# Five of the shared expert's sixteen groups run behind the two expert-order phases

## The chip, the cores and the metric

One core of a Trainium2 chip runs the whole program. The metric is device time in microseconds (us) of one execution; the kernel before takes 1400.27 us as the median of three runs (1399.1 to 1401.64). Engines are PE (TensorE), DVE (VectorE), ACT (ScalarE), POOL (GpSimd) and SP (SyncE, here a DMA queue).

## The reference

Input is `L0_attn_encodings`, 8 sequences of 512 tokens of 256 values, so 4096 tokens. A causal attention block with residual and layer norm comes first; the change leaves it alone. Then the mixture of experts:

```python
probs = softmax(gelu(xf @ router_w1 + router_b1) @ router_w2 + router_b2)
topk_p, topk_i = top_k(probs, 2); topk_p = topk_p / sum(topk_p)
v, integrated = 0, xf
for _ in range(2):
    ctx = concat([integrated, v])
    shared_ctrl = gelu(ctx @ shared_w1 + shared_b1) @ shared_w2 + shared_b2
    x_sh, v_sh = _inl(shared_ctrl, integrated, v, mu)
    ctrl = the same with the weights of each token's two experts of eight
    x_r, v_r = _inl(ctrl, integrated, v, mu), weighted by topk_p, summed over the two
    halt = sigmoid(gelu(integrated @ halt_w1 + halt_b1) @ halt_w2 + halt_b2)
    integrated += halt * (sw * x_sh + (1 - sw) * x_r - integrated)
    v += halt * (sw * v_sh + (1 - sw) * v_r - v)
refined = gelu(integrated @ refine_w1 + refine_b1) @ refine_w2 + refine_b2
x = layernorm(xf + (xf + integration_weight * refined))

def _inl(ctrl, xs, vs, mu):          # a, b, g = the three thirds of ctrl
    v_next = sigmoid(a) * vs - softplus(b) * (xs - mu)
    return xs + 0.1 * sigmoid(g) * v_next, v_next
```

## The kernel before, in words

All of the change is in `experts`. Tokens are in 8 groups of 4 tiles of 128. The state is in SBUF, `xs` (x less mu) and `vs` (v). Work on controls comes in units, numbered over the whole program; two units' buffers (`ct`, `rb`, by the parity of the number) are in flight. There are four kinds:

- S1, the shared expert of iteration one, by group (`W_S1`, units 0 to 7). Its hidden rows (`hl_all`, in the `xg` buffer) are made in the routing stage ahead of it. PE does `control`, ACT `tanhs` and `logs`, DVE `absolute`, `product`, `first_velocity` and `add_shared1`.
- B, iteration one in expert order, 18 quads of 4 tiles (units 8 to 25). POOL has scattered the tokens' rows to `xs_dram` by expert; SP loads a quad's rows (`load_rows`, ring of 5 in `xg`) and stores its results (`store_results`) to `rs1_dram`. PE turns the rows, ACT casts the turned rows, DVE takes the low parts (`lows`), PE makes the hidden, ACT does its gelu and DVE its low part.
- S2, the shared expert of iteration two by group (units 26 to 33), with the halt gate. Ahead of it DVE must fold in iteration one's routed results: POOL gathers two rows a token from `rs1_dram` (`gather1`, ring `CBS` of 6 tiles in `xg`), and `combine1(g)` adds them to the state of a group. SP then stores the group's state to `xv_dram`.
- D, iteration two in expert order (units 34 to 51). POOL gathers the rows of a quad from `xv_dram` (`gather_state`, ring `D_RING`), results go to `rs2_dram`, and behind it `gather2` and `combine2(g)` fold them in ahead of the refine stage.

Each engine runs its units in the same software pipeline, in iteration n: DVE does `product` of n-1, `hidden` of n+1, `turned` (lows) of n+2, then for B `relus` and `absolute` of n and the last product of n-1; in S2 the velocity and the addition of n-1, `absolute` of n and `combine1(n+3)`; PE does the hidden of n+1, the turn of n+2 and `control` of n; ACT the gelu of n+1, the casts of n+2, `tanhs` and `logs` of n. `ew_done` counts finished units, and a unit's result buffer comes free with its store (`rs_stored`) or addition (`acc_done`). POOL starts `gather1` when all of B is done and stored (`ew_done` at `W_S2`), `gather_state(3)` when all of S2 is done (`W_D`), and `gather2` when all of D is (`EWS`). Behind D, DVE prepares the bias rows of the refine stage, then alternates `combine2`, `refine_low`, `take` (the residual) and the layer norm.

## Time and profile before

| | us |
|---|---|
| median of three runs | 1400.27 (1399.1 to 1401.64) |
| the profiled execution | 1396.11 |
| its span, first to last instruction | 1394.3 |
| busy PE / DVE / ACT / POOL | 973.2 / 969.2 / 855.7 / 461.9 |
| mean granted clock of TensorE | 0.836 of 2.4 GHz |

Attention and normalization take the first 580 us or so. Of the rest, routing runs to 654, S1 to 726, B to 892, the fold-in with S2 from there to 1062, D to 1261, and the fold-in with the refine stage to the end. In the rows below times are microseconds from the span's start; L2135 is line 2135 of the kernel; `<-` in brackets names what ended the idle time of the engine before an instruction. The clock is in parts of full speed.

### The profile page before, as it was taken

The numbers are of one execution on the slowest core, as the hardware profiler recorded it, in microseconds if no ns is written. First come the engines' busy times: TensorE is split into PE (matmuls) and PEld (weight loads), VectorE is DVE, ScalarE is ACT, GpSimd is POOL, SyncE is SP. The second block draws the span as 40 slices with busy tenths as digits, with TensorE's granted clock in tenths as the row PEclk, the third lists the DMA queues.
The fourth block names the chain that finished last, engine by engine and source line by source line (L and its number), as shares of the span: only waits on it lengthen the run. The fifth ranks groups of instructions, "written<-read, shape, count | busy, mean of one in ns | idle before, by whom it ended". The sixth has DMA issues, their size and how long they took to land.

```text
span 1394.3 us, 20700 instructions
## 1 busy us (share of the span) xinstructions
PE 973.2 (70%) x6481; PEld 560.3 (40%) x6481; DVE 969.2 (70%) x2488; ACT 855.7 (61%) x1188; POOL 461.9 (33%) x494
## 2 busy tenths in 40 slices
PE   8386776868776775666327767178787888862996
PEld 5032333424242333332115545044455666541664
DVE  3964655565656523696877999549987998984885
ACT  4053544545354452544757989447787999991797
POOL 0121323222322222987600000275434433105750
PEclk9567988889797886866558788679998999995999
DMA  4202121211302104823222555486443544315552
GB/s 134 84 31 77 35 74 55 68 49 60 92 31 62 29 31 132 201 85 129 93 65 76 191 187 172 164 281 218 151 122 104 170 145 143 92 48 164 147 164 76
DMA packets 114000, 154.46 MB, mean 111 GB/s; under 512 B 19456, under 2 KB 89563, under 8 KB 113767
## 3 DMA queue, kind: packets, MB, share of 16 engines
q1 hardware_dynamic: 96490, 99.49, 22.8%
q0 software_dynamic: 17408, 53.64, 12.6%
q8 instruction: 60, 0.98, 0.3%
q14 instruction: 42, 0.34, 0.1%
HBM read 87.53 MB, written 65.22 MB: 110 GB/s over the span
## 4 chain that ended last, share of the span: by engine, by line
DVE 18%; ACT 15%; PE 14%; issue 7%; POOL 4%; DMA 3%; SPq 1%; ACTq 0%; POOLq 0%; DVEq 0%
PE exp_ps L2135 4%; ACT ct L1534 3%; ACT ct L1545 2%; DVE state L1960 2%; DVE rb L1876 2%; DVE rb L1874 2%; POOL xg L1391 2%; PE exp_ps L2113 2%; ACT L1546 2%; DMA rs_dram<-rb 2%; ACT e_xT L1458 1%; DVE ct L1852 1%; POOL xg L1424 1%; DVE rb L1894 1%; ACT ct L1523 1%
## 5 line engine op out<-in xcount | busy, mean ns | idle before, releaser
L594 DVE CUSTOM_DVE_ANT_0 masked<-att_ps,mask_q 128x256 bf16<-128x256 f32 (+3 forms) x512 | 220.8, 487 | 165.5 <-PE att_ps L751 163.7
L528 ACT ACTIVATE probs<-att_ps 128x1024 f32<-128x1024 f32 x160 | 161.4, 1032 | 200.0 <-PE att_ps L756 199.2
L435 POOL TENSOR_SCALAR_AFFINE_SELECT probs<-probs 128x256 f32<-128x256 f32 (+2 forms) x160 | 82.9, 547 | 332.2 <-ACT probs L528 332.2
L1391 POOL DMA_INDIRECT xg<-rs_dram,pos x64 | 71.5, 1117 | 238.3 <-DMA rs_dram<-rb 206.8
L2113 PE MATMUL exp_ps<-e_ident,state 128*128 128x128 f32 x400 | 62.4, 308 | 103.0 <-DVE state L1960 31.8
L2135 PE MATMUL exp_ps<-w_top,h_hl 128*128 (+2 forms) x280 | 85.9, 370 | 63.3 <-issue 31.5
L751 PE MATMUL att_ps<-k_stack,q_stack 48*128 48x256 f16 (+3 forms) x512 | 74.6, 352 | 74.3 <-DVE row_max L594 46.4
L2252 PE MATMUL exp_ps<-e_xT,w 128*128 128x128 f16 x432 | 103.3, 240 | 29.3 <-DVE e_xT L1667 26.0
L826 PE MATMUL att_ps<-probs,values 128*32 128x512 f32 (+3 forms) x1024 | 105.6, 568 | 5.5 <-DVE attn L628 5.3
L2254 PE MATMUL exp_ps<-e_xT,w 128*128 128x128 f16 x432 | 103.5, 240 | 0.0
L2253 PE MATMUL exp_ps<-e_xT,w 128*128 128x128 f16 x432 | 100.6, 234 | 0.0
L2113 PEld LDWEIGHTS exp_ps<-e_ident,state 128*128 128x128 f32 x400 | 51.3, 158 | 117.0 <-issue 49.7
L1534 ACT ACTIVATE ct<-exp_ps 128x768 f32<-128x768 f32 x104 | 86.6, 833 | 9.4 <-PE exp_ps L2135 7.4
L756 PE MATMUL att_ps<-q_stack,k_stack 50*128 50x256 f16 (+3 forms) x512 | 69.7, 334 | 30.2 <-DVE res L636 17.2
L1458 ACT CAST e_xT<-exp_ps 128x512 f16<-128x512 f32 x124 | 65.7, 609 | 32.1 <-PE exp_ps L2113 32.1
L2135 PE MATMUL exp_ps<-w_low,h_h 128*128 (+2 forms) x280 | 85.0, 367 | 0.0
L1667 DVE TENSOR_TENSOR e_xT<-exp_ps,e_xT 128x512 f16<-128x512 f32 x124 | 78.6, 684 | 7.9 <-ACT e_xT L1458 6.8
L1874 DVE TENSOR_TENSOR rb<-rb,ct 128x1024 f32<-128x1024 f32 x52 | 63.6, 1223 | 23.3 <-ACT ct L1545 21.9
L1375 POOL DMA_INDIRECT xs_dram<-state,pos x64 | 71.4, 1115 | 19.9 <-issue 18.6
L2135 PEld LDWEIGHTS exp_ps<-w_top,h_hl 128*128 128x128 f16 x280 | 27.4, 102 | 110.3 <-issue 92.5
L751 PEld LDWEIGHTS att_ps<-k_stack,q_stack 48*128 48x128 f16 x512 | 23.4, 99 | 116.8 <-issue 54.5
L1545 ACT ACTIVATE ct<-ct,half 128x1024 f32<-128x1024 f32 x52 | 59.7, 1149 | 13.9 <-DVE ct L1852 12.9
(290 smaller groups left out, 2566.3 us busy)
## 6 DMA issues: line engine op xcount, KB each, us to landing
rs_dram<-rb SPq DMA_DIRECT2D x18, 1024.0 KB, 4.5
xg<-xs_dram SPq DMA_DIRECT2D x72, 130.0 KB, 2.1
rs_dram<-rb SPq DMA_DIRECT2D x18, 512.0 KB, 2.9
parts_dram<-parts SPq DMA_DIRECT2D x32, 256.0 KB, 2.5
xv_dram<-state SPq DMA_DIRECT2D x16, 512.0 KB, 4.4
q_stack<-parts_dram SPq DMA_DIRECT2D x96, 64.0 KB, 2.3
k_stack<-parts_dram SPq DMA_DIRECT2D x96, 64.0 KB, 2.3
x_in<-in_L_attn_encodings SPq DMA_DIRECT2D x8, 512.0 KB, 4.3
```

Source lines behind the costliest of these rows:

```text
L528: nc.scalar.activation(probs[:, quad % 2, 2 * wave:2 * wave + 2, :], src, ACT.Exp).then_inc(free, 1)
L594: return v.tensor_tensor_reduce(masked[:, bank, cols], ps[:, MAXIMA + bank, cols], mask_q[:, TOK - n:], 1.0, LOWEST, ALU.add, ALU.max, row ...
L751: return t_.matmul(out, stacked(q_stack, s, a, STACK, pair, slice(i * P, (i + 1) * P)), stacked(k_stack, s, a, STACK, pair, slice(0, (i + ...
L826: last = t_.matmul(ps[VW * j:VW * (j + 1), OUTPUTS, i * P:TOK], values[b % 2][:, i, h, :], probs[:, g % 2, bank, cols], start=(i == 0), st ...
L1391: g_.indirect_dma_start(cb1(t)[:, k, :], None, rs1_dram, IndirectOffsetOnAxis(pos[:, 2 * t + k:2 * t + k + 1], 0)).then_inc(cb_full[t % CB ...
L1534: last = s.activation(ct[:, par, i, :], raw, ACT.Tanh, scale=0.5)
L1874: v.tensor_tensor(m, m, b, ALU.subtract).then_inc(dve_step, 1)
L2113: last = t_.transpose(dst[:, t * P:(t + 1) * P], tiles(t), ident[:])
L2135: last = t_.matmul(dst[:, a - parts[0][0]:z - parts[0][0]], stationary, moving[:, ds(w_at + a, z - a)], start=(j == 0), stop=(j == 1))
L2252: t_.matmul(o, hi, xT[:, 0, c, tok], start=(c == 0), stop=False)
L2253: t_.matmul(o, hi, xT[:, 1, c, tok], start=False, stop=False)
L2254: t_.matmul(o, lo, xT[:, 0, c, tok], start=False, stop=False)
```

## The change

Only the order of units changes, and what hangs on their numbers: 5 groups of S1, the 18 quads of B, the last 3 groups of S1; then 6 groups of S2, the 18 quads of D, the last 2 groups of S2. The list `UNITS` replaces the four bounds; `uses`, waits and ring fills follow it. The hidden rows of the three late S1 groups move from `xg` to the unused part of `vs` (`shared_h`), with a memset of 64 partitions each in the routing stage and one wait of ACT for the weights' split that is read from there. Gathers start when B (or D) is done and stored, not when the last unit is. `combine1(0)` and `combine1(1)` come in the pipeline iterations of the late S1 groups, `combine1(2)` ahead of the loop of S2, then two a unit. `gather_state(3)` waits for group 3 of S2; `D_RING` is 5 and `CB2S` 18, since groups 6 and 7 of `vs` stay in use. `combine2(0)` comes between the updates of the two late S2 groups. Buffers of the refine stage (`x1b`, `iw`, bias rows) move into `w1`. DVE waits for the scatters of groups 5 to 7 before it rewrites `pos`.

```diff
-        CBS, CB2S = 6, 24
-        B_RING, D_RING = 5, 7
+        CBS, CB2S = 6, 18
+        B_RING, D_RING = 5, 5
...
+        def shared_h(g):
+
+            if g < EARLY_1:
+                return hl_all[:, 2 * g, :], hl_all[:, 2 * g + 1, :]
+            late = view(vs_flat.bitcast(F16), 2 * g * NT * D, 2, TOK)
+            return late[:, 0, :], late[:, 1, :]
...
-        iw = ct_flat[:, 4096:4096 + D]
-        rf_b2 = ct_flat[:, 4096 + D:4096 + 2 * D]
-        bias_rows = ct_flat.bitcast(F16)[:, 2 * (4096 + 2 * D):2 * (4096 + 2 * D) + D]
-        bias_part = ct_flat.bitcast(F16)[:, 2 * (4096 + 2 * D) + D:2 * (4096 + 2 * D) + 2 * D]
-        bias_acc = ct_flat[:, 4096 + 3 * D:4096 + 4 * D]
+        w1_16 = w1[:].rearrange("p a c e r h -> p (a c e r h)")
+        w1_words = w1_16.bitcast(F32)
+        x1b = [view(w1_words, 1024 * i, NT, D) for i in range(2)]
+        iw = w1_words[:, 2048:2048 + D]
+        rf_b2 = w1_words[:, 2048 + D:2048 + 2 * D]
+        bias_acc = w1_words[:, 2048 + 2 * D:2048 + 3 * D]
+        bias_rows = w1_16[:, 2 * (2048 + 3 * D):2 * (2048 + 3 * D) + D]
...
-        W_S1, W_B, W_S2, W_D = 0, GROUPS, GROUPS + QUADS, 2 * GROUPS + QUADS
-        EWS = 2 * GROUPS + 2 * QUADS
+        EARLY_1, EARLY_2 = 5, 6
+        UNITS = ([("S1", g) for g in range(EARLY_1)] + [("B", q) for q in range(QUADS)]
+                 + [("S1", g) for g in range(EARLY_1, GROUPS)]
+                 + [("S2", g) for g in range(EARLY_2)] + [("D", q) for q in range(QUADS)]
+                 + [("S2", g) for g in range(EARLY_2, GROUPS)])
+        AT = {unit: n for n, unit in enumerate(UNITS)}
+        W_B, W_S2 = AT["B", 0], AT["S2", 0]
+        B_END, D_END = AT["B", QUADS - 1] + 1, AT["D", QUADS - 1] + 1
...
+        def hiddens_before(n):
+
+            kind, i = UNITS[n]
+            return i if kind == "S1" else GROUPS + i if kind == "B" else n
...
-            for i in range(2):
-                sync.wait_ge(rs_stored[i], 16 * stores_before(EWS, i))
+            sync.wait_ge(ew_done, D_END)
...
             pool.wait_ge(pos_ready, GROUPS + 1)
-            pool.wait_ge(ew_done, W_S2)
+            pool.wait_ge(ew_done, B_END)
             for i in range(2):
-                pool.wait_ge(rs_stored[i], 16 * stores_before(W_S2, i))
+                pool.wait_ge(rs_stored[i], 16 * stores_before(B_END, i))
...
                     pool.wait_ge(comb_done, TILES)
                 if q == 3:
-                    pool.wait_ge(ew_done, W_D)
+                    pool.wait_ge(ew_done, AT["S2", GROUPS // 2 - 1] + 1)
                 if q >= D_RING:
-                    pool.wait_ge(ew_done, W_D + q - D_RING + 1)
...
-            pool.wait_ge(ew_done, EWS)
+            pool.wait_ge(ew_done, D_END)
             for i in range(2):
-                pool.wait_ge(rs_stored[i], 16 * stores_before(EWS, i))
+                pool.wait_ge(rs_stored[i], 16 * stores_before(D_END, i))
...
+                if g == EARLY_1:
+                    act.wait_ge(w2_ready, 1)
+                gelu_hidden(AT["S1", g], f"rs{g}", shared_h(g)[0], True)
                 if g == 0:
...
+                if g >= EARLY_1:
+                    v.memset(shared_h(g)[1][HID:P, :], 1.0)
...
+            def product1(n):
+                product(n, xg_it1(index(n))[:, :, 0:D] if is_kind(n, "B") else tokens(index(n)))
+
+            def update1(n):
+                first_velocity(n)
+                if is_shared(n):
+                    add_shared1(index(n))
...
+            for n in range(W_B):
+                absolute(n)
+                if n:
+                    product1(n - 1)
+                    update1(n - 1)
+            product1(W_B - 1)
+            update1(W_B - 1)
+            for g in range(EARLY_1, GROUPS):
+                dve.wait_ge(pairs_moved[g], 16 * 2 * NT)
+            v.tensor_copy(pos[:], pos_f[:]).then_inc(pos_ready, 1)
+
+            turned1(0)
+            hidden1(0)
+            turned1(1)
+            for n in range(W_B, W_S2):
+                if n > W_B:
+                    product1(n - 1)
+                if is_kind(n + 1, "B"):
+                    hidden1(index(n + 1))
+                if is_kind(n + 2, "B"):
+                    turned1(index(n + 2))
+                if is_kind(n, "B"):
+                    relus(n)
+                absolute(n)
+                if n > W_B:
+                    update1(n - 1)
+                if n > B_END:
...
-                    velocity(n, vs[:, g * NT:(g + 1) * NT, :])
...
+                    velocity(n, vs[:, g * NT:(g + 1) * NT, :], n + 1 if n >= D_END and n + 1 < EWS else None)
...
+            for g in range(COMBINED, 1):
+                combine1(g)
             turned2(W_S2)
-            combine1(1)
+            for g in range(max(COMBINED, 1), 2):
+                combine1(g)
             hidden2(W_S2)
             turned2(W_S2 + 1)
-            combine1(2)
+            for g in range(max(COMBINED, 2), 3):
+                combine1(g)
             for n in range(W_S2, EWS):
...
-                if n <= W_D:
+                if n <= AT["D", 0]:
                     absolute(n)
-                if n + 3 < W_D:
-                    combine1(n + 3 - W_S2)
+                for g in range(3 + 2 * (n - W_S2), min(GROUPS, 5 + 2 * (n - W_S2))):
+                    combine1(g)
+                if n > D_END:
+                    combine2(n - D_END - 1)
...
-            combine2(0)
+            for g in range(EWS - D_END - 1, 1):
+                combine2(g)
             lows("e", 0, KC)
-            combine2(1)
+            for g in range(max(EWS - D_END - 1, 1), 2):
+                combine2(g)
```

## Rows read from the trace of the kernel before

**Rows 1.** Windows: PE, PEld, DVE, ACT, POOL busy, then clock, DMA share, GB/s.

```profile
core 0: us, PE busy (x) PEld busy (x) DVE busy (x) ACT busy (x) POOL busy (x), PEclk, DMA share, GB/s
746.41:891.77 145.36, 95.59 (x668) 64.29 (x666) 132.54 (x182) 128.99 (x148) 0.00 (x0) 0.84 0.52 171
891.77:934.56 42.79, 19.98 (x72) 12.20 (x72) 18.12 (x28) 8.40 (x14) 29.17 (x29) 0.67 0.74 239
1079.80:1247.00 167.20, 140.44 (x1213) 100.16 (x1211) 150.16 (x177) 162.53 (x252) 49.26 (x46) 1.00 0.41 124
```

**Rows 2.** Timeline of DVE, S1: start us, us, engine line operation.

```profile
686.79 1.22 DVE L1874 TENSOR_TENSOR rb<-rb,ct 128x1024 f32<-128x1024 f32 x1
...
695.48 1.22 DVE L1874 TENSOR_TENSOR rb<-rb,ct 128x1024 f32<-128x1024 f32 x1
...
725.66 0.19 DVE L1921 CAST pos<-pos_f 128x64 uint32<-128x64 f32 x1
```

**Rows 3.** Timeline of SP, PE and DVE, loads and turns at B's start.

```profile
693.23 26.61 SPq L1249 DMA_DIRECT2D xg<-xs_dram  x20
...
732.38 1.94 PE L2113 MATMUL exp_ps<-e_ident,xg 128*128 128x128 f32 x8 [1.97 <-issue]
...
735.58 0.16 DVE L1924 TENSOR_SCALAR ids<-xg 128x4 uint32<-128x4 uint32 x1
```

**Rows 4.** Source view of L1249, the row loads.

```profile
DMA to landing us min/median/max: 1.9/2.1/4.6
```

**Rows 5.** Timeline of DVE and POOL, end of B.

```profile
886.71 1.22 DVE L1894 SCALAR_TENSOR_TENSOR rb<-ct,rb 128x1024 f32<-128x1024 f32 x1
...
896.86 0.99 POOL L1391 DMA_INDIRECT xg<-rs_dram,pos  x1 [206.76 <-DMA rs_dram<-rb]
```

**Rows 6.** Chain that ended last, store of B's last quad: start us, us, what.

```profile
891.77 4.26 DMA rs_dram<-rb
```

**Rows 7.** Timeline of DVE, first pause.

```profile
921.24 2.08 DVE L1960 SCALAR_TENSOR_TENSOR state<-xg,nwx,state 128x512 f32<-128x512 f32 x3 [0.72 <-DMA xg<-rs_dram,pos]
...
925.00 0.36 DVE L1673 COPY h_h<-h_hl 64x512 f16<-64x512 f16 x1 [1.68 <-ACT h_hl L1480]
...
941.15 0.69 DVE L1852 TENSOR_SCALAR ct<-ct 128x1024 uint32<-128x1024 uint32 x1 [5.28 <-ACT ct L1534]
```

**Rows 8.** Timeline of POOL and DVE, S2.

```profile
960.26 1.22 POOL L1391 DMA_INDIRECT xg<-rs_dram,pos  x1 [4.88 <-DVE state L1960]
...
1005.11 5.38 DVE L1960 SCALAR_TENSOR_TENSOR state<-xg,nwx,state 128x512 f32<-128x512 f32 x8
```

**Rows 9.** Source view of L1391, gathers: ns min/median/max, first and last start.

```profile
L1391 POOL DMA_INDIRECT xg<-rs_dram,pos x64: 942/956/5002, 896.9 to 999.0; - x64
```

**Rows 10.** Timeline of POOL, gather of D's quad 3.

```profile
1060.03 0.95 POOL L1410 DMA_INDIRECT state<-xv_dram,ids  x1 [27.67 <-DVE rb L1889]
```

**Rows 11.** Timeline of DVE, first products of D's quads 0, 1 and 2.

```profile
1063.57 1.23 DVE L1874 TENSOR_TENSOR rb<-rb,ct 128x1024 f32<-128x1024 f32 x1 [1.22 <-ACT ct L1545]
...
1079.80 1.23 DVE L1874 TENSOR_TENSOR rb<-rb,ct 128x1024 f32<-128x1024 f32 x1 [0.72 <-ACT ct L1545]
...
1090.97 1.22 DVE L1874 TENSOR_TENSOR rb<-rb,ct 128x1024 f32<-128x1024 f32 x1 [0.91 <-ACT ct L1545]
```

**Rows 12.** Timeline of ACT, the logarithms of D's quads 15 and 17.

```profile
1235.67 1.15 ACT L1545 ACTIVATE ct<-ct,half 128x1024 f32<-128x1024 f32 x1
...
1253.48 1.15 ACT L1545 ACTIVATE ct<-ct,half 128x1024 f32<-128x1024 f32 x1
```

**Rows 13.** Timeline of DVE, behind D.

```profile
1269.45 0.43 DVE L2066 SCALAR_TENSOR_TENSOR ct<-ct 128x256 f32<-128x256 f32 x1 [8.54 <-DMA ct<-in_L_ffn_refine_b]
...
1276.61 3.25 DVE L2036 SCALAR_TENSOR_TENSOR state<-xg,nwx,state 128x256 f32<-128x256 f32 x8 [2.78 <-DMA xg<-rs_dram,pos]
...
1281.76 1.49 DVE L1667 TENSOR_TENSOR e_xT<-exp_ps,e_xT 128x512 f16<-128x512 f32 x2 [1.90 <-ACT e_xT L1458]
...
1297.96 3.25 DVE L2036 SCALAR_TENSOR_TENSOR state<-state,nwx 128x256 f32<-128x256 f32 x8 [3.32 <-DMA state<-rs_dram,pos]
...
1301.13 1.22 DVE L2050 TENSOR_TENSOR rb<-exp_ps,rb 128x1024 f32<-128x1024 f32 x1
```

More of the change, by code:

```diff
@@ L1931, in hidden1 @@
             def hidden1(q):
-                n = W_B + q
-                hidden(n, f"bh{q}", h_hl[:, n % 2], h_h1[:, n % 2])
-            turned1(0)
-            hidden1(0)
-            turned1(1)
-            for q in range(QUADS):
-                if q:
-                    product(W_B + q - 1, xg_it1(q - 1)[:, :, 0:D])
-                if q + 1 < QUADS:
-                    hidden1(q + 1)
-                if q + 2 < QUADS:
-                    turned1(q + 2)
-                relus(W_B + q)
-                absolute(W_B + q)
-                if q:
-                    first_velocity(W_B + q - 1)
-            product(W_S2 - 1, xg_it1(QUADS - 1)[:, :, 0:D])
-            first_velocity(W_S2 - 1)
+                n = AT["B", q]
+                hidden(f"bh{q}", h_hl[:, n % 2], h_h1[:, n % 2])
             def combine1(g):
@@ L1962, in combine1 @@
                                                    ALU.add).then_inc(dve_step if k == 0 else comb_done, 1)
+            for n in range(W_B):
+                absolute(n)
[23 more added lines that the diff above has]
+                if n > B_END:
+                    combine1(n - B_END - 1)
+            product1(W_S2 - 1)
+            update1(W_S2 - 1)
+            COMBINED = W_S2 - B_END - 1
             def halts(g):
@@ L2336, in _ @@
                         at = stage_hidden(n + 1, es)
-                    if W_S2 <= n + 1 < W_D and n + 1 < end:
-                        halt_logits(n + 1 - W_S2)
                     if n + 2 < end:
                         turn_stage(n + 2)
-                    es = control(n, h_hl[:, n % 2], h_h1[:, n % 2], here, quad_of(n + 2) if n + 2 < end else None)
+                    es = control(n, *both_h(n), here, quad_of(n + 2) if n + 2 < end else None)
             pe.wait_ge(rf_in, 16 * 3)
```

176 lines of the change are left out of this document (86 added, 90 removed).

## The prediction, made before the changed kernel ran

> **What bounds the kernel now.** I read the windows by stage first. In the expert-order phase of iteration one (B, 18 quads) DVE is busy 132.5 of 145.4 us; in that of iteration two (D, 18 quads) ACT 162.5 of 167.2 us. In the pause behind B, DVE works 18.1 of 42.8 us, PE 20.0, ACT 8.4, while POOL issues gathers without a break [rows 1]. So there are busy phases with one full engine, and a pause behind each of the two, where everything hangs on one chain: last quad, its store, then gathers by POOL. The timelines of DVE, ACT and POOL, read next, give the order of the links. The change puts work of the full engines (three shared groups of iteration one, two of iteration two) into the pauses. What matters is how much of it fits in before the gathered rows are there, and what it makes late in DVE's queue. All clock times below are the old trace's.
>
> **1. Front.** DVE's period in the first shared stage is 695.48 - 686.79 = 8.69 us, and the stage ends at 725.66 [rows 2]. Three groups fewer end it at 725.66 - 26.07 = 699.6. But then B's first quad waits for its rows: SP issues the 20 row loads from 693.23 on, 26.61 / 20 = 1.33 us each [rows 3] (what holds it back is POOL's scatters, which don't move), landing after 2.1 us [rows 4]: quad 0 is there at 693.2 + 5.3 + 2.1 = 700.6. Turn, casts and lows of a quad take 735.58 - 732.38 = 3.2 us [rows 3], so its lows end at 703.9. Before, they ended 1.3 us behind 725.66, at 727.0. B moves by **-23.1** instead of -26.1; the rows of quads 1 to 4 follow every 5.3 us and a quad needs 8, so they aren't late. The three added memsets of 64x512 lie in this wait of 4 us; the like-sized copy behind a quad's gelu takes 0.36 [rows 7], so some 1 us together, which would cost that much if the rows were early. DVE's new wait for the scatters' landing has only quad 0's lows behind it, which need the rows anyway. B's 18 quads keep their order and their work.
>
> **2. End of B.** In its loop DVE does the absolute of the next unit ahead of the last product of a quad. Behind the last quad there is now a next unit, group 5, and ACT's relu for it goes into the result buffer of quad 16, so it waits until that is stored: 886.71 + 1.22 = 887.9 [rows 5], and 4.26 for a store [rows 6], 892.2. Relu, tanh, absolute and last product (some 0.6, 1.0, 0.7, 1.2) end the last quad at 895.7 instead of 891.8. POOL's first gather moves from 896.86 [rows 5] to 900.8, **+4.0**.
>
> **3. First pause.** DVE does group 5 (done 906.1), then waits for combine 0, whose last rows land some 13 us behind the first gather: done at 915.7. Group 6 follows, to 922.7. Combine 1 ended at 921.24 + 2.08 = 923.3, 26.5 behind the first gather [rows 5, 7], so now at 927.3; group 7 takes 6.4, to 933.6. All three groups are in. But DVE's part of iteration two's first group is queued behind them, at 933.6 instead of 925.00. From it to that group's absolute there is a chain of PE, ACT and DVE, 941.15 - 925.00 = 16.15 [rows 7], so the absolute comes at 949.7: **+8.6**, the 4.0 of step 2 in it.
>
> **4. To the last combine.** Before, five combines stand in five iterations, from 941.15 [rows 7] to 1005.11 + 5.3 = 1010.4 [rows 8]: 69.3 us, 15.8 an iteration. Now there are two in each of two iterations and one in the third: 69.3 - 2 x 15.8 + 2 x 5.3 = 48.3. To that come waits: the ring holds 6 tiles and a double combine eats 8, so the last two are issued (2.6 us a tile) while DVE works; by hand 1.4 us in the first, 1.3 in the second: 51.0, **-18.4**. POOL waits 4.88 us on the ring now [rows 8], so it has room, but 16 gathers of 1.31 are 21 us in an iteration of 23.
>
> **5. Start of D.** Quad 3's gather waits for the whole shared stage of iteration two: POOL stands 27.67 us and starts at 1060.03 [rows 10]. The first two products of D are 1079.80 - 1063.57 = 16.2 us apart, the next two 11.2 [rows 11]. It will wait for group 3 alone, which is done before POOL comes to it: **-5.0**. The shorter ring (5 for 7) leaves a gather two iterations, 22 us, for 5.3 of issue and 4 of landing; cover for it would be gone only at twice that latency. The turns of D's first quads stand as far behind the last combine as before, so nothing new is late there.
>
> **6. Tail.** D's last two iterations now carry the turns and hiddens of groups 6 and 7 on ACT: 11.2 + 12.4 (an estimate: a D iteration and one with the router's gelu and logits) in place of 1253.48 - 1235.67 = 17.8 [rows 12], **+5.8**; and the last quad's final product stands behind the absolute of group 6, which waits for four tanhs, +3.1. The last quad ends at 1269.8 instead of 1269.45 - 8.54 = 1260.9, and the gathers start 8.9 later. DVE then: group 6 to 1280.2, a wait for combine 0 until 1276.61 + 8.9 = 1285.5, combine to 1288.7, group 7 to 1297.0. The bias rows, done until now in the pause (1269.45 to 1273.8), come behind it: 1301.3. Lows of refine 0 end at 1302.6 (before 1283.2), its hidden chain takes 10.1 from there, lows and combine 2 another 4.5: first take at 1317.2 instead of 1301.13 [rows 13], +16.1. And the wait of 3.32 for gathers at 1297.96 [rows 13], in which ACT got ahead with refine 1, is gone: +2. Together **+18.1**. Behind it runs ACT's steady period, with gathers two groups ahead, as before.
>
> **Sum:** -23.1 + 8.6 - 18.4 - 5.0 + 18.1 = -19.8, some -20 us. The profiled execution took 1396.1 (span 1394.3 and 1.8 around it), 4.2 under the median of the three, 1400.3. So some 1376 for such an execution, and **1380** for the median.
>
> Two prices have far ends. A gather issues in 956 ns by the median and 5002 at the longest [rows 9], and the long one falls where DVE runs without a gap. One such in each stretch where POOL sets the pace would cost 4 us; in steps 3 and 4 together 0 to 10. I take 0 to 1, since 64 of them took 71.5 us, 1.1 each, most beside busy combines. Step 6 adds waits of different engines end to end; if groups 6 and 7 overlap better, it is +10 rather than +18.
>
> **Rivals.** (a) *POOL slows beside DVE.* The gathers of the first pause now run beside 19 us of group work. If half of them lengthen as the worst did, up to 10 us are lost: 1390. For it speaks the 5.00; against it that mean of 1.1. The Trainium skill (SBUF — State Buffer, "SBUF: two separate sides") says that a DVE operation in a two-port mode keeps GpSimd from writing DMA descriptors until it ends; by that rule each absolute and each scaling of a group could hold a gather back for its own length, which speaks against putting them here. The trace shows long gathers only now and then.
> (b) *The chains are shorter than walked*, in steps 3 and 6: 8 us more gained, 1372.
> (c) *Slower: D loses its clock.* D's PE runs at a granted 1.00 and is busy 140 of 167 us, 9.4 a quad; the pause had 0.67 [rows 1]. At 0.67 the 9.4 become 14, and with its waits for ACT an iteration some 16 instead of 11.2, 5 us a quad. The shared stage ahead of D is shorter now and has denser waits. It decides from the fourth quad on (4 x 5 = 20); with ten quads so, -20 + 50: 1430. Against: in the old D the clock was back at 1.00 right behind the stall at its start.
> (d) *It fills nothing:* waits for stores and rows take the place of all that is moved, both pauses grow by what was put in: about 1400.
>
> **Chances.** Forecast 0.58, (a) 0.17, (b) 0.15, (c) 0.05, (d) 0.05. The forecast's own range is 1374 to 1387, since the walk has some 40 links; (a) and (b) widen it to 1370 to 1392, with 0.15 left out. A measurement of this kernel tells about 0.2% (2.8 us) from no change. Faster 0.90, same 0.04, slower 0.06.
>
> **What would show it.** Right: first product of B near 746.4 - 23.1 = 723.3; its last quad done near 872.7; one DVE wait of some 4 us ahead of combine 0 and one of 5 ahead of the shared groups' last product; the last combine of iteration one's results ending near 977; D's first two products 11 apart; the first take near 1279. Wrong: a DVE wait of over 5 us for quad 0's rows (step 1), DVE waits for gathers of over 12 us in the first pause and double combines (a), a granted clock under 0.9 in D (c). The prediction as a whole falls if one of the new places in DVE's queue waits for an engine that I walked as early.

## The result, and the profile after

The changed kernel takes 1393.33 us (median of 20 executions, 1388.2 to 1401.1) against 1400.74 (20 executions, 1397.9 to 1405.7) for the one before: ratio 0.9946, 95% interval 0.9932 to 0.9959. It is faster by 7.4 us where 20 were forecast, and it lies 1.3 us outside the range.

The two profiled executions are closer to each other than the medians, 1392.72 (span 1390.6) against 1396.11 (span 1394.3). One reason is ahead of anything the change touches: GpSimd's first scatter starts at 586.08 in the trace of before and at 590.66 in the trace after.

The timeline of POOL, before:

```profile
586.08 1.20 POOL L1375 DMA_INDIRECT xs_dram<-state,pos  x1 [0.70 <-POOL tile_no L1367]
```

The timeline of POOL after: the first scatter, the first gather of iteration one's results, the two stops at the ring, the first gather of iteration two's results. Columns are start, length, engine, line, operation and, in brackets, the idle time before it and what ended it.

```profile
590.66 1.20 POOL L1406 DMA_INDIRECT xs_dram<-state,pos  x1 [0.70 <-POOL tile_no L1398]
...
883.89 0.99 POOL L1422 DMA_INDIRECT xg<-rs_dram,pos  x1 [188.70 <-DMA rs_dram<-rb]
...
939.19 1.21 POOL L1422 DMA_INDIRECT xg<-rs_dram,pos  x1 [5.70 <-DVE state L1973]
...
964.63 1.21 POOL L1422 DMA_INDIRECT xg<-rs_dram,pos  x1 [4.89 <-DVE state L1973]
...
1251.48 1.48 POOL L1455 DMA_INDIRECT xg<-rs_dram,pos  x1 [54.66 <-DMA rs_dram<-rb]
```

So I compare stretches, not clock times. A number called "moved" below is already free of that 4.58 us.

The windows of after, for the same three stretches as [rows 1] (phase B with its last quad, the pause, the regular part of phase D):

```profile
core 0: us, PE busy (x) PEld busy (x) DVE busy (x) ACT busy (x) POOL busy (x), PEclk, DMA share, GB/s
726.24:878.72 152.48, 105.42 (x684) 67.92 (x682) 132.91 (x183) 133.72 (x154) 0.00 (x0) 0.80 0.49 163
878.72:925.17 46.45, 21.82 (x68) 11.50 (x66) 37.87 (x64) 22.02 (x28) 32.44 (x30) 0.69 0.73 225
1057.62:1225.40 167.78, 144.34 (x1230) 102.95 (x1229) 148.88 (x176) 163.24 (x256) 54.98 (x52) 1.00 0.43 130
```

The pause is now filled: DVE works 37.9 of 46.5 us there, where it worked 18.1 of 42.8 [rows 1]. Phase D keeps its granted clock of 1.00. Both aims are met, and still little time is gained. The timeline of DVE after, at the places that the prediction walked, tells where it went:

```profile
726.24 1.23 DVE L1908 TENSOR_TENSOR rb<-rb,ct 128x1024 f32<-128x1024 f32 x1 [1.22 <-ACT ct L1578]
...
870.97 1.23 DVE L1908 TENSOR_TENSOR rb<-rb,ct 128x1024 f32<-128x1024 f32 x1
...
876.89 0.69 DVE L1886 TENSOR_SCALAR ct<-ct 128x1024 uint32<-128x1024 uint32 x1 [3.44 <-ACT ct L1556]
...
877.50 1.22 DVE L1928 SCALAR_TENSOR_TENSOR rb<-ct,rb 128x1024 f32<-128x1024 f32 x1
...
918.57 0.28 DVE L1705 COPY h_h<-h_hl 64x512 f16<-64x512 f16 x1
...
929.71 0.28 DVE L1705 COPY h_h<-h_hl 64x512 f16<-64x512 f16 x1 [4.54 <-ACT h_hl L1511]
...
936.24 0.69 DVE L1886 TENSOR_SCALAR ct<-ct 128x1024 uint32<-128x1024 uint32 x1 [5.15 <-ACT ct L1567]
...
949.34 2.08 DVE L1973 SCALAR_TENSOR_TENSOR state<-xg,nwx,state 128x512 f32<-128x512 f32 x3 [3.80 <-DMA xg<-rs_dram,pos]
...
961.68 0.69 DVE L1886 TENSOR_SCALAR ct<-ct 128x1024 uint32<-128x1024 uint32 x1 [0.87 <-ACT ct L1567]
...
974.60 2.08 DVE L1973 SCALAR_TENSOR_TENSOR state<-xg,nwx,state 128x512 f32<-128x512 f32 x3 [3.52 <-DMA xg<-rs_dram,pos]
...
987.36 0.69 DVE L1886 TENSOR_SCALAR ct<-ct 128x1024 uint32<-128x1024 uint32 x1 [1.30 <-ACT ct L1567]
...
987.97 5.38 DVE L1973 SCALAR_TENSOR_TENSOR state<-xg,nwx,state 128x512 f32<-128x512 f32 x8
...
1057.62 1.23 DVE L1908 TENSOR_TENSOR rb<-rb,ct 128x1024 f32<-128x1024 f32 x1 [0.91 <-ACT ct L1578]
...
1237.91 1.22 DVE L1908 TENSOR_TENSOR rb<-rb,ct 128x1024 f32<-128x1024 f32 x1 [0.91 <-ACT ct L1578]
...
1264.27 3.25 DVE L2059 SCALAR_TENSOR_TENSOR state<-xg,nwx,state 128x256 f32<-128x256 f32 x8 [5.66 <-DMA xg<-rs_dram,pos]
...
1275.61 0.42 DVE L2116 SCALAR_TENSOR_TENSOR w<-w 128x256 f32<-128x256 f32 x1
...
1295.98 1.22 DVE L2100 TENSOR_TENSOR rb<-exp_ps,w 128x1024 f32<-128x1024 f32 x1 [0.49 <-PE exp_ps L2422]
```

They answer to [rows 5, 7, 8, 11 and 13]. Taken as stretches between the same operations in both traces:

| stretch | before | after | moved | forecast |
|---|---|---|---|---|
| to B's first product, 746.41 and 726.24 | | | -24.8 | -23.1 |
| B's first product to its last (888.01 and 870.97) | 141.6 | 144.7 | +3.1 | 0 |
| to the first gather | 8.9 | 12.9 | +4.1 | +4.0 |
| to the absolute of S2-0 | 44.3 | 52.4 | +8.1 | +4.6 |
| to the end of the last combine (1010.4 and 993.3) | 69.3 | 57.1 | -12.2 | -18.4 |
| to the product of D's quad 1 | 69.4 | 64.3 | -5.1 | -5.0 |
| to that of quad 15 (1236.85 and 1214.54) | 157.1 | 156.9 | -0.1 | 0 |
| to the first take | 64.3 | 81.4 | +17.2 | +18.1 with the next row |
| to the end | 93.2 | 94.6 | +1.5 | |
| sum | | | -8.2 | -19.8 |

The sum of -8.2, from one execution of each, is near the medians' -7.4. The missing 11.6 us stand in three rows: +3.1 inside phase B, +3.5 in the first pause, +6.2 in the combines. The front gave 1.7 more than forecast, and the start of D and the tail came out within a microsecond.

Read in the fence above what ended the waits. From the absolute of S2-0 at 936.24 to the last combine there are two waits for gathered tiles, 3.80 us at 949.34 and 3.52 at 974.60, both for the rows of the eighth and last tile of a pair of combines, and three for ScalarE, 5.15, 0.87 and 1.30. The first of the two waits can be followed through. DVE frees the first tile of the ring, and GpSimd goes on at 939.19. The four gathers of the last two tiles are issued by 944.4, and the last rows are there at 949.34: 10.2 us in all. DVE had only 6.4 us of work left at 939.19 and waited for the rest. The source view of the gathers after, as in [rows 9]:

```profile
L1422 POOL DMA_INDIRECT xg<-rs_dram,pos x64: 942/998/2157, 883.9 to 979.1; - x64
```

Their longest is 2.2 us now, not 5.0, and 64 of them take 66.9 us, fewer than the 71.5 of before. Taken together, the gathers did not slow beside a busy DVE, and the four ahead of the first wait took 1.02 to 1.21 us each. GpSimd even stood still, 5.70 and 4.89 us, waiting until DVE freed a tile of the ring. The Trainium skill (SBUF — State Buffer, "SBUF: two separate sides") says that DVE in a two-port mode keeps GpSimd from writing descriptors. This trace doesn't settle whether that price was paid anywhere: the gather at 902.00, beside DVE's absolute of 902.06, took 0.95 us, no more than the median of before, while a few took longer, 2.16 us at the most (at 911.89). In sum it is small, as the 66.9 us show.

### The profile page after: what moved, and what is told of

It is laid out like the page before. It is cut to its first block, busy times and chain, and to the rows that moved or that the text cites. A ratio compares the mean times of both kernels' runs of the same rounds, so it can differ in the third digit from the quotient of the medians.

```text
span 1390.6 us, 20706 instructions
## 1 busy us (share of the span) xinstructions
PE 971.5 (70%) x6481; PEld 558.3 (40%) x6481; DVE 970.5 (70%) x2491; ACT 854.6 (61%) x1188; POOL 459.4 (33%) x494
## 4 chain that ended last, share of the span: by engine, by line
DVE 16%; ACT 15%; PE 15%; issue 7%; DMA 4%; POOL 2%; SPq 1%; ACTq 0%; POOLq 0%; DVEq 0%
PE exp_ps L2187 4%; ACT ct L1567 3%; ACT ct L1578 2%; PE exp_ps L2165 2%; ACT L1579 2%; ACT e_xT L1489 2%; DVE state L1973 1%; DMA rs_dram<-rb 1%; DVE rb L1910 1%; DMA xg<-rs_dram,pos 1%; DVE rb L1908 1%; PE exp_ps L2406 1%; PE exp_ps L2408 1%; PE exp_ps L2407 1%; POOL xg L1422 1%
## 5 line engine op out<-in xcount | busy, mean ns | idle before, releaser
L1422 POOL DMA_INDIRECT xg<-rs_dram,pos x64 | 66.9, 1046 | 217.9 <-DMA rs_dram<-rb 188.7
L2165 PE MATMUL exp_ps<-e_ident,state 128*128 128x128 f32 x352 | 53.8, 302 | 84.2 <-DVE gates L2012 28.5
L756 PE MATMUL att_ps<-q_stack,k_stack 50*128 50x256 f16 (+3 forms) x512 | 69.7, 334 | 30.1 <-DVE res L636 17.2
L1441 POOL DMA_INDIRECT xg<-xv_dram,ids x48 | 51.7, 1077 | 108.0 <-DVE rb L1923 77.7
L2165 PEld LDWEIGHTS exp_ps<-e_ident,state 128*128 128x128 f32 x352 | 44.4, 156 | 96.8 <-issue 33.6
L1578 ACT ACTIVATE ct<-ct,half 128x1024 f32<-128x1024 f32 x52 | 59.7, 1149 | 24.2 <-DVE ct L1886 23.4
L2165 PE MATMUL exp_ps<-e_ident,xg 128*128 128x128 f32 x336 | 51.8, 307 | 29.7 <-issue 21.5
```

The source lines that it names most:

```text
L1578: s.activation(b, b, ACT.Ln, scale=0.5, bias=half[:, 0:1]).then_inc(ln_done, 1)
L2165: last = t_.transpose(dst[:, t * P:(t + 1) * P], tiles(t), ident[:])
```

## Experiments

Each was run beside the kernel before on the same chip, in three rounds on three chips, and all ratios are to the kernel before of the same round. "Against the change" below is the difference between such a ratio and the 0.9946 above. Each has an interval of 0.13 to 0.26% to either side, so a difference of two is uncertain by 3 to 4.5 us. Three theories stand behind them: that each half of the change brings what the prediction's terms say; that the pairs of combines cost what the halves bring; and that further places in DVE's queue and in the ring of rows, each of some microseconds, hold back the rest.

### Which half brings what

Both halves are set by one line:

```diff
-        EARLY_1, EARLY_2 = 5, 6
+        EARLY_1, EARLY_2 = 5, 8        # first half only; 8, 6: second only; 8, 8: neither; 6, 6: two late
```

**First half only.** 

> The first half of the change alone: three late groups of iteration one, all eight groups of iteration two ahead of phase D (the doubled combines, the rings and the places of the tail's buffers as in the change). Theory A, terms as the profile of the changed kernel shows them: against the changed kernel two more S2 units of 13.5 us stand ahead of phase D (+27.0) and the tail gives back 18.6, so about 8 us slower than the changed kernel, 1401 us, no different from the kernel before (ratio 0.998 to 1.004). Theory B, terms as the prediction had them (-14.5 for the front and the first pause, -23.4 for steps 4 and 5, +27.0 for the two units): -11 us, 1390 us (ratio 0.992). B's two-beat of 7.9 and 9.4 to 10.3 us per pair of quads stays if it comes from the odd number of units ahead of phase B.

Measured: 1400.02, ratio 0.9992 (0.9976 to 1.0009).

**Second half only.** 

> The second half alone: all eight groups of iteration one ahead of phase B, two late groups of iteration two. Theory A (terms of the profile after: the first half was worth -24.8 in front, +3.1 in phase B, +12.1 in the end of B and the first pause, together -9.5): about 9.5 us slower than the changed kernel, 1403 us, ratio to the kernel before 1.000 to 1.003. Theory B (terms of the prediction: -18.4 - 5.0 + 18.1): -5 us, 1395 us, ratio 0.996. Phase B, with eight units ahead of it, should take 141.6 us from its first product to its last if the three extra microseconds came with the odd number, and about 144.7 if they came with the clock of the run.

Measured: 1402.39, ratio 1.0007 (0.9992 to 1.0022). B's first product to its last took 141.9 us.

**Neither.** 

> No late group at all; what is left of the change is the combines of iteration one in pairs behind the first S2 units, the shorter rings of phase D and the gathers, quad 3's earlier gather and the moved buffers of the tail. Theory A: +9.5 (no first half) and +8.4 (two more units of 13.5 ahead of phase D, the tail's 18.6 saved) on the changed kernel, 1411 us, about 10 us slower than the kernel before: the pairing alone loses time, through the two waits of 3.8 and 3.5 us for gathers in the pairs. Theory B: -18.4 - 5.0 + 27.0 = +4 us, 1404 us. If neither: 1400, and the pairing is free.

Measured: 1412.02, ratio 1.0067 (1.004 to 1.0093), slower than before. B took 142.3 us.

What is left when no group is late, the combines in pairs, the shorter rings and the moved buffers, is called the frame below. With the changed kernel these are a table of two by two. In us of 1400.7, against the kernel before: neither half +9.4, the first alone -1.1, the second alone +1.0, both -7.6. So the first half is worth 10.5 us and the second 8.4, each counted from that +9.4, and together they bring 17.0, nearly their sum. Either half alone only pays for what the frame of the change costs, which is why each looks like nothing. Theory A, whose terms come from the profile after, is within 1 us in all three. Theory B, the prediction's terms, is 10, 7 and 8 us too low: about the same error three times, so most of it sits in what all three have in common, the frame.

The trace with neither half says what the frame costs. The timeline of DVE in its two pairs of combines:

```profile
955.59 0.75 DVE L1973 SCALAR_TENSOR_TENSOR state<-xg,nwx,state 128x512 f32<-128x512 f32 x1 [1.76 <-DMA xg<-rs_dram,pos]
...
959.78 2.08 DVE L1973 SCALAR_TENSOR_TENSOR state<-xg,nwx,state 128x512 f32<-128x512 f32 x3 [3.44 <-DMA xg<-rs_dram,pos]
...
985.79 2.08 DVE L1973 SCALAR_TENSOR_TENSOR state<-xg,nwx,state 128x512 f32<-128x512 f32 x3 [3.87 <-DMA xg<-rs_dram,pos]
```

From S2-0's absolute to D's first product it takes 138.2 us there and 122.4 before. Of the 15.8 more, 9.3 are waits for gathered tiles (the three above and one of 0.27), where the kernel before has none. A second part is that an iteration doesn't shrink by what is taken out of it: the two that lost their combine of 5.3 us took 12.8 and 12.5 us, where they had taken 15.3 and 16.3, so only 6.3 of 10.6 us came back. The earlier gather of quad 3 gives 4.5 us back between D's first two products. The shorter rings show nothing: D's quads 1 to 15 take 157.0 us in both traces, and the first take comes 46.8 us behind D's last product against 46.5. The moved buffers could account for 1.7 us at the most, behind the first take. So nearly all of the frame's cost stands in the pairs. All stretches of this trace together are 14 us longer than before, where the medians say 9.4; single executions differ by as much.

**Two late groups of iteration one.** 

> The change with two late groups of iteration one in place of three. The front gives back one group (+8.7 us), and the end of phase B loses one shared unit with the combine behind it (12.5 us between the last two products there), but that combine (6.5 us of VectorE) then has to go into the first pause. Theory A (the pause is filled by its waits for ScalarE and for gathers, so the combine fits in it only in part): 0 to +3 us on the changed kernel, 1393 to 1396. Rival (the three units overfill the pause): 2 to 4 us faster than the changed kernel, 1390. Six units ahead of phase B is even: its 18 quads take 141.6 us from first to last product if the parity made them longer, about 144.7 if it did not.

Measured: 1396.8, ratio 0.9962 (0.9946 to 0.9979), 2 us slower than the change, less than the uncertainty. That fits theory A and speaks against the rival. The third late group is worth little, though it frees 8.7 us in front. B's length here was 143.1 us, between the two values named, so parity alone doesn't explain it.

### The pairs of combines

One combine of each pair goes ahead of the last unit's update:

```diff
+                pair = range(3 + 2 * (n - W_S2), min(GROUPS, 5 + 2 * (n - W_S2)))
+                for g in pair[0:1]:
+                    combine1(g)
                 if n > W_S2:
                     update2(n - 1)
                 if n <= AT["D", 0]:
                     absolute(n)
-                for g in range(3 + 2 * (n - W_S2), min(GROUPS, 5 + 2 * (n - W_S2))):
+                for g in pair[1:2]:
                     combine1(g)
```

> The change with each pair of combines taken apart: the first of a pair ahead of the last group's update and of the absolute value, the second behind it. Theory A (step 4 lost its time to the pair itself: VectorE frees six ring tiles only while it combines, and waited 3.8 and 3.5 us for the pair's last gathers, and 5.2 us for ScalarE ahead of the first pair): the waits for gathers inside the pairs go below 1.5 us and the 5.2 us are filled, 5 to 9 us faster than the changed kernel, 1385 to 1389. Rival B (GpSimd's gathers are the limit, two of 1.05 us a tile whatever the order): the waits only move, within 2 us of the changed kernel, 1392 to 1394. Rival C (the combine ahead of the update delays the ends that TensorE and ScalarE wait for): slower by up to 5 us.

Measured: 1386.51, ratio 0.9896 (0.9876 to 0.9915), 7 us faster than the change. But the profiled execution, at 1394.68, was the slowest of its six, and in its trace the waits had only moved (the two longest are 3.08 and 3.46 us). The median spoke for theory A, the profile for rival B. So it ran again, with the ring of rows enlarged (below) in both versions:

> The pairs of combines taken apart, with six quads of rows in phase B's ring, so that the ring's effect is out of the comparison (against the changed kernel with six quads alone, ratio 0.9913 to the kernel before). Theory A (taking the pairs apart gains by itself, as the median of that run said, 5 us): ratio 0.986 to 0.988, and phase D's first product less than 172 us behind phase B's last. Rival B (the waits for gathers only move from the pair's end into it, as the profile of that run said: 3.1 and 3.5 us instead of 3.8 and 3.5, and 174.6 against 175.5 us between those two products): ratio 0.990 to 0.992.

Measured: 1382.63, ratio 0.9881 (0.9862 to 0.9901), 4.5 us faster than the larger ring alone (0.9913), which is about the uncertainty of that difference. The stretch speaks more clearly: from B's last product to D's first it took 170.1 us against 175.8. The timeline of DVE, pairs apart and larger ring, from the first absolute of S2 to its last combine:

```profile
927.81 0.69 DVE L1886 TENSOR_SCALAR ct<-ct 128x1024 uint32<-128x1024 uint32 x1
...
930.39 2.08 DVE L1973 SCALAR_TENSOR_TENSOR state<-xg,nwx,state 128x512 f32<-128x512 f32 x3 [1.23 <-DMA xg<-rs_dram,pos]
...
934.91 0.75 DVE L1973 SCALAR_TENSOR_TENSOR state<-xg,nwx,state 128x512 f32<-128x512 f32 x1 [2.44 <-DMA xg<-rs_dram,pos]
...
936.38 2.07 DVE L1973 SCALAR_TENSOR_TENSOR state<-xg,nwx,state 128x512 f32<-128x512 f32 x3 [0.72 <-DMA xg<-rs_dram,pos]
...
946.09 0.75 DVE L1973 SCALAR_TENSOR_TENSOR state<-xg,nwx,state 128x512 f32<-128x512 f32 x1 [1.24 <-DMA xg<-rs_dram,pos]
...
947.40 2.08 DVE L1973 SCALAR_TENSOR_TENSOR state<-xg,nwx,state 128x512 f32<-128x512 f32 x3 [0.56 <-DMA xg<-rs_dram,pos]
...
968.94 2.08 DVE L1973 SCALAR_TENSOR_TENSOR state<-xg,nwx,state 128x512 f32<-128x512 f32 x3 [0.69 <-DMA xg<-rs_dram,pos]
```

Theory A has the sign and the size, but only half of its reason holds. The six waits for gathers in this kernel's S2 (1.23, 2.44, 0.72, 1.24, 0.56 and 0.69) still sum to 6.9 us, where the larger ring alone had 4.36 and 4.34: they were spread more than removed, as rival B says. What went is the 7.0 us of waits for ScalarE ahead of the three absolutes (5.15, 0.87, 0.98 there): a combine now stands in front of them, and in this stretch none is left. In the kernel before, with one combine an iteration, the same stretch held no wait for gathers at all; GpSimd refilled the ring behind each combine, [rows 8]. So the two pairs cost 7.3 to 9.3 us of waits for gathers in the traces (7.3 in the changed kernel, 8.7 with the larger ring, 9.3 with neither half), and their order a further part that can be had back.

The other way is fewer pairs:

```diff
-                for g in range(3 + 2 * (n - W_S2), min(GROUPS, 5 + 2 * (n - W_S2))):
+                for g in [[3, 4], [5], [6], [7], []][min(n - W_S2, 4)]:
                     combine1(g)
```

> The change with the five last combines of iteration one as 2, 1, 1, 1 behind S2-0 to S2-3 in place of 2, 2, 1. Theory A (the pair is costly but phase D's first rows need the last combine, and TensorE takes their transposes ahead of S2-4's control): VectorE saves one pair's waits and 6 us to the S2-3 product, but the last combine ends at about 1001, rows land 12.6 us behind it, S2-4's control then stalls, and phase D's first product comes 0 to 8 us later than in the changed kernel: 1393 to 1401. Rival B (there is slack between the last combine and D's rows): 3 to 6 us faster, 1387 to 1390.

Measured: 1396.13, ratio 0.9979 (0.9962 to 0.9997), 4.6 us slower than the change. Theory A. The timelines of DVE, POOL and PE in this kernel:

```profile
990.91 5.38 DVE L1973 SCALAR_TENSOR_TENSOR state<-xg,nwx,state 128x512 f32<-128x512 f32 x8
...
1010.95 0.69 DVE L1699 TENSOR_TENSOR e_xT<-exp_ps,e_xT 128x512 f16<-128x512 f32 x1 [10.91 <-ACT e_xT L1489]
```

```profile
1001.62 0.95 POOL L1441 DMA_INDIRECT xg<-xv_dram,ids  x1 [17.40 <-DMA xv_dram<-state]
```

```profile
1009.18 3.67 PE L2165 MATMUL exp_ps<-e_ident,xg 128*128 128x128 f32 x16 [13.38 <-DMA xg<-xv_dram,ids]
```

The last combine ends at 990.91 + 5.38 = 996.3; the rows for D's first quad are asked for at 1001.62 and turned at 1009.18. TensorE takes these turns ahead of S2-4's control and stood 13.38 us, and DVE 10.91. From B's last product to D's first it took 178.5 us against 175.5. The pairs are the price of having only six groups ahead of D: in the changed kernel the last combine stands two iterations ahead of the first turn, here one, and one is too little.

### One late group of iteration two

With seven groups ahead of D only two combines stand in one iteration, one ahead of the absolute and one behind it, and the rest come singly:

```diff
-        EARLY_1, EARLY_2 = 5, 6
+        EARLY_1, EARLY_2 = 5, 7
...
+                for g in {0: [3]}.get(n - W_S2, []):
+                    combine1(g)
                 if n > W_S2:
                     update2(n - 1)
                 if n <= AT["D", 0]:
                     absolute(n)
-                for g in range(3 + 2 * (n - W_S2), min(GROUPS, 5 + 2 * (n - W_S2))):
+                for g in {0: [4], 1: [5], 2: [6], 3: [7]}.get(n - W_S2, []):
                     combine1(g)
```

> One late group of iteration two in place of two, with the combines as 2, 1, 1, 1 and the first of them ahead of S2-0's absolute value. One more S2 unit of 13.5 us ahead of phase D, one fewer behind it (the two cost 18.6 us in the changed kernel, e1 against the changed kernel gives 27.0 - 18.6), and enough units behind the last combine that no control stalls. Theory A (the second late group costs 10 to 12 us in the tail, as much as it saves ahead): 4 to 9 us faster than the changed kernel, 1385 to 1390. Rival B (a late group always costs the tail 9.3 us and saves 13.5, so two beat one): 0 to 2 us slower than the same order with two late groups, 1388 to 1394.

Measured: 1379.16, ratio 0.9853 (0.9831 to 0.9874), 13 us faster than the change, more than any theory gave. The timeline of DVE in its tail (last product of D, start of the bias rows, the first combine of iteration two, the first take):

```profile
1233.33 1.23 DVE L1908 TENSOR_TENSOR rb<-rb,ct 128x1024 f32<-128x1024 f32 x1 [0.91 <-ACT ct L1578]
...
1250.23 0.42 DVE L2118 SCALAR_TENSOR_TENSOR w<-w 128x256 f32<-128x256 f32 x1
...
1257.10 3.25 DVE L2059 SCALAR_TENSOR_TENSOR state<-xg,nwx,state 128x256 f32<-128x256 f32 x8 [2.69 <-DMA xg<-rs_dram,pos]
...
1282.47 1.22 DVE L2102 TENSOR_TENSOR rb<-exp_ps,w 128x1024 f32<-128x1024 f32 x1
```

Ahead of D, one more unit of 13.5 us is done, and yet it takes only 2.0 us longer from B's last product to D's first (177.4 for 175.5). The other 11.5 came back as the pairs went: one wait for gathers of 2.96 us is left in this kernel's S2.

In the tail it is 49.1 us from the last product of D to the first take, 58.1 in the changed kernel (1237.91 to 1295.98), 46.5 before. D's last two iterations, between the products of quads 15 and 17, take 17.8 us before, 21.4 here and 23.4 in the changed kernel. So the first late group costs 2.6 + 3.6 = 6.2 us there, and the second 9.0 + 2.0 = 11.0 more. But this run changes another thing with it: the bias rows stand in front of the first combine, which then waits 2.69 us for its gathers. In the changed kernel they come behind it, and the experiment on the bias below shows that this order alone costs 5.4 of the 9.0 us. What the second late group itself costs in the tail is then 5.6 us, about as much as the first.

### The ring of rows in phase B

```diff
-        xg = sb("xg", [P, 3 * NT * 2 * D + 48], F32)
+        xg = sb("xg", [P, 3 * NT * 2 * D + 96], F32)
-        B_RING, D_RING = 5, 5
+        B_RING, D_RING = 6, 5
```

> The change with six quads of rows in phase B's ring in place of five (48 more words a partition): each quad's rows are asked for one quad earlier. Theory A (phase B is 3.1 us longer with fewer units ahead because the transposes find a quad's rows not landed, three waits of 0.8 to 1.0 us in the changed kernel and none before, each of which costs its pair of quads 1 to 2 us): no such wait, 141.6 us from B's first product to its last, 3 us faster, 1390. Rival B (TensorE's granted clock, 0.82 there against 0.85, or another rhythm of the engines): the waits for rows go, and phase B still takes 144 to 145 us; no change, 1393.

Measured: 1389.63, ratio 0.9913 (0.9889 to 0.9937), 4.6 us faster than the change. B's first product to its last took 140.6 us, and 141.2 and 141.0 in the two other kernels here that have this ring. The seven traces with five units ahead of B and the old ring have 144.5 to 146.0. The waits view of phase B in the changed kernel, then with the larger ring: engine, what it waited at and for, total us, times, longest.

```profile
ACT ct L1556 <- PE exp_ps L2187: 10.4, 10, 1.6
DVE rb L1899 <- ACT ct L1556: 10.2, 10, 1.4
PE exp_ps L2165 <- DMA xg<-xs_dram: 2.4, 3, 1.0
```

```profile
ACT ct L1556 <- PE exp_ps L2187: 7.7, 9, 1.2
DVE rb L1899 <- ACT ct L1556: 6.3, 7, 1.0
```

TensorE's three waits for rows are gone, and with them 2.7 us of ScalarE's for TensorE's control and 3.9 of DVE's for ScalarE. Theory A: a late set of rows delays a turn by 1 us, the control behind it misses its place, and four of B's quads take 9.4 to 10.3 us instead of 8.9. The rival that it is the granted clock falls: from B's first product to its last it was 0.85 in the trace with only the first half, whose B took 145.5 us, and 0.85 in that of before, with 141.6. Why the rows come just late with five or six units ahead of B, and not with eight, where the ring is the same, stays open. With six quads the question no longer matters for the time.

### The order at the last quads, and the bias

```diff
+                if n == B_END:
+                    update1(n - 1)
                 absolute(n)
-                if n > W_B:
+                if n > W_B and n != B_END:
                     update1(n - 1)
...
-                    velocity(n, xg_it2(index(n))[:, :, D:], n + 1 if n + 1 < EWS else None)
+                    velocity(n, xg_it2(index(n))[:, :, D:], n + 1 if n + 1 < D_END else None)
+                    if n + 1 == D_END and n + 1 < EWS:
+                        absolute(n + 1)
```

> The change with the last quad of each expert phase finished before the absolute value of the shared unit behind it. At the end of phase B VectorE waits 2.4 us for ScalarE and takes 0.7 us for that absolute value ahead of quad 17's last operation, and at the end of phase D 0.7 and 0.7. Theory A (those ends start the two gathers, steps 2 and 6 of the prediction): the first gather starts 3 us earlier after phase B's last product, the second 1.4 us earlier, and all that follows comes with them: 3 to 4.5 us faster than the changed kernel, 1389 to 1390. Rival B (the late absolute value makes the shared unit's logarithms and product late, and the pause is filled with them): both gathers start earlier, nothing else does, 1392 to 1394.

Measured: 1387.0, ratio 0.9909 (0.9887 to 0.9931), 5.2 us faster than the change. The timelines of DVE and POOL behind B's last quad:

```profile
869.33 1.23 DVE L1908 TENSOR_TENSOR rb<-rb,ct 128x1024 f32<-128x1024 f32 x1
...
871.85 1.23 DVE L1928 SCALAR_TENSOR_TENSOR rb<-ct,rb 128x1024 f32<-128x1024 f32 x1
...
875.16 0.69 DVE L1886 TENSOR_SCALAR ct<-ct 128x1024 uint32<-128x1024 uint32 x1 [2.09 <-ACT ct L1556]
```

```profile
878.24 1.96 POOL L1422 DMA_INDIRECT xg<-rs_dram,pos  x1 [184.54 <-DMA rs_dram<-rb]
```

The first gather starts 8.9 us behind B's last product, as before the change, instead of 12.9, and the first product of S2 comes 3.1 us earlier with it. The second gather starts 1.2 us earlier against D's last product. Theory A, and 0.7 us beyond its range.

The bias rows ahead of the first combine of iteration two:

```diff
+                if n == D_END + 1:
+                    bias_prep()
                 if n > D_END:
                     combine2(n - D_END - 1)
...
+            if EWS == D_END:
+                bias_prep()
```

`bias_prep` holds the operations that stood at the second place, behind S2-7.

> The change with the eleven small operations on the refine bias (4.2 us) taken ahead of the first combine of iteration two, where VectorE waited 5.7 us for gathers, instead of behind S2-7. Theory A (in the tail VectorE's order sets the first take: the low halves of group 0 waited for the bias): the wait falls to 1.5 us and the first take comes 3.5 to 4.2 us earlier, 1389. Rival B (the take is set by the gathers or by TensorE and ScalarE behind them): the take moves by under 1 us, 1393.

Measured: 1387.59, ratio 0.9905 (0.9882 to 0.9927), 5.8 us faster than the change. In its trace the wait ahead of that combine is short, in the timeline of DVE:

```profile
1265.04 3.25 DVE L2059 SCALAR_TENSOR_TENSOR state<-xg,nwx,state 128x256 f32<-128x256 f32 x8 [1.55 <-DMA xg<-rs_dram,pos]
```

5.66 us became 1.55, and the first take came 5.4 us sooner behind D's last product (52.7 for 58.1). Theory A, and 1.2 us beyond its range.

### Together

One late group of iteration two with the combines as 2, 1, 1, 1, the larger ring, the last quads first:

> Together: one late group of iteration two with the combines as 2, 1, 1, 1, six quads of rows in phase B's ring, and the last quads finished before the absolute value behind them. If the gains add (0.9853 to the kernel before for the first, 3 to 4.6 us for the ring, 3 to 4 for the last quads): 1371 to 1374 on a kernel before of 1400, ratio 0.980. If the last quads' order gains nothing: 0.982. If the ring's gain was the alternation of that run alone: 0.984.

Measured: 1372.85, ratio 0.9801 (0.9782 to 0.982), 28 us faster than the kernel before and 20 faster than the change. The gains add.

That one late group of iteration two beats two is not shown by this. Two late groups with the pairs apart and the larger ring stand at 0.9881; if the gains of the bias (0.0041) and of the last quads (0.0037) added there as well, they would come to 0.980 too. That is an estimate from the four ratios, and no such kernel was run.

## Why the forecast missed

1. **Front: right, and small in error.** The quad's rows were late as forecast, 1.7 us less than forecast: the 20 loads went out in 21.67 us, 1.08 each, against the 1.33 of [rows 3]. The first product came 24.8 us sooner.
2. **"B's 18 quads keep their order and their work": the work stayed, the length did not.** +3.1 us. The term was 0 because the order was unchanged; the ring experiment shows that the rows of the next quads had no slack left, and the prediction had not asked how much they had. It is a cost that the prediction didn't name.
3. **End of B: right.** 4.1 for 4.0, and the place (the absolute ahead of the last quad's final operation) is shown by the experiment that swaps them. The cause of the wait was right too. DVE waited 3.44 us for ScalarE, and ScalarE's relu had itself waited for the store of quad 16, as the timeline of ACT after shows:

```profile
875.28 0.60 ACT L1563 ACTIVATE rb<-exp_ps 128x512 f32<-128x512 f32 x1 [2.01 <-DMA rs_dram<-rb]
```
4. **First pause: the work fits, the price was too low.** +8.1 for +4.6. S2-0's hidden part began 34.7 us behind the first gather (918.57 - 883.89), forecast 32.8; and the chain from it to S2-0's absolute took 17.7 us, forecast 16.2. The first 1.9 us are mostly DVE's own work: combine 0 ended 15.7 us behind the first gather for 14.9, and combine 1 had no wait for rows left, but stood behind group 6. The walk let it end at 927.3 by the gathers, where its own 915.7 + 7.0 + 5.3 gives 928.0. The other 1.5 us come from one product of TensorE in that chain, the first of S2-1's hidden part. The timelines of PE, before and after:

```profile
927.84 1.96 PE L2281 MATMUL exp_ps<-e_xT,wrh 128*128 128x512 f32 x4 [0.88 <-ACT e_xT L1560]
```

```profile
921.33 3.61 PE L2332 MATMUL exp_ps<-e_xT,wrh 128*128 128x512 f32 x4 [0.88 <-ACT e_xT L1592]
```

The granted clock over the first is 1.00 (2.4 GHz), over the second 0.52, close to the lower level of 1.2. Ahead of the slow one TensorE had stood 2.99 us for DVE's `gates`, which come behind group 7 in DVE's queue; before the change it stood 0.49 us there. So the late place in DVE's queue cost more than its lateness. That the stop is what lowered the clock is argued from these rows, and no run tested it.
5. **To the last combine: the failed step.** -12.2 for -18.4, the largest miss. The prediction named the waits inside the pairs and their reason, the ring of 6 tiles against 8, and priced them at 1.4 and 1.3 us. They measured 3.80 and 3.52: from GpSimd's restart to the landing of the last rows 10.2 and 10.0 us pass, and DVE has 6.4 us of work in that time. That is 4.6 of the 6.2 us. Another 1.2 are longer waits for ScalarE ahead of the absolutes, 0.87 and 1.30 for the 0.5 or so that an old iteration held. The runs bear it out: the frame without late groups costs 9.4 us, and taking the pairs apart gives 4.5 to 7 us back. The rival that POOL slows beside DVE gave nearly the right time, 1390, and its sign came out too (12.1 us of waits for gathers in the pause and the pairs, where the prediction had asked for over 12). But its mechanism is refuted by the trace: the 64 gathers took less time in all, and DVE's long waits are for tiles that POOL couldn't start, because the ring was full when they were due. So the nearness of its time is luck.
6. **Start of D and D itself: right.** -5.1 for -5.0. The clock stayed at 1.00, so the rival of a lost clock falls.
7. **Tail: right in size.** 18.7 for 18.1, with its parts: 23.4 us for D's last two iterations (forecast 23.6), 5.66 ahead of the first combine (forecast 5.3), and the bias rows behind it, whose cost the experiment shows. What it did not ask is whether the second late group earns its place. It costs the tail 5.6 us, or 11.0 with the bias rows where they are, and forces the pairs; with one late group and the combines nearly all single, 13 us more were gained.

The forecast of the median also carried 4.2 us from a single profiled execution to the median of three. The profiled execution of before stood 4.6 us under its median of 20, of after 0.6 under. That is not part of the miss in the sum.

## What to carry to other kernels

Where work moves into a pause, price the bunching that it forces elsewhere: a ring of buffers is refilled while its consumer does something else, so two uses in a row wait where one would not. Test each half of a two-part change, and the frame without either; two halves that each look like nothing can be two gains hiding one loss. And add the moved work one unit at a time, and look at what each unit forces elsewhere: here the second late group cost the tail no more than the first, but it took the place that kept the combines single.

## What the runs showed of the hardware that was not expected

Executions of one kernel on one core spread by 3 to 13 us (1388.2 to 1401.1, 20 of them, for the changed kernel), and part of it is there before this change's code runs: the first scatter started between 586.0 and 592.5 us in the fourteen traces. So one profile can stand 8 us from its kernel's median, as that of the split pairs did, and a gain of 5 us can't be read from two clock times, only from stretches between the same operations. Phase B's quads alternate between a short one of 7.9 us and a long one, 8.5 to 9.2 us before the change. With five units ahead the long ones reached 9.4 to 10.3 in places, and a single extra buffer brought it back to 9.2 at the most.
